# A graph network's last pass: which engine scales, shifts and divides by degree

### Which function is being tuned?

```python
def layer_3(x, src, dst, edge_type):            # R = 3 relations
    xs = x[src]
    msg = sum(where(edge_type == r, xs @ relation_weights[r], 0) for r in range(R))
    agg = segment_sum(msg, dst, N)
    deg = maximum(segment_sum(ones(E), dst, N), 1.0)
    h = x @ lin_w.T + lin_b + agg / deg[:, None]
    mu, var = mean(h), mean((h - mu) ** 2)      # over the features
    return ln_gamma * (h - mu) * rsqrt(var + eps) + ln_beta
x = layernorm(x + layer_3(x, src, dst, edge_type))
```

### What was edited?

The division by the degree leaves the last pass: a table of reciprocal in-degrees is written to DRAM at the start, the edge pass gathers one per edge by the edge's target (GpSimd), and VectorE multiplies the three type masks of a group by it. In the last pass the multiplication by gamma goes from GpSimd to VectorE, and GpSimd keeps the addition of beta to the state, now without a lag behind the transposes. `LOW` goes from 5 to 1, so ScalarE scales seven of eight nodes, and `LAG` from 3 to 2; the last stages come one step earlier.

```diff
--- before.py
+++ after.py
@@ -61,6 +61,8 @@
         Z0 = dram("layer0_sums", (NP + TRASH, D))
 
         CT = dram("degree_roots", (NP, 2))
+
+        RT = dram("degree_reciprocals", (NP, 2))
         A1, A2, A3 = (dram(f"edge_sums_{n}", (NP + TRASH, D)) for n in ("1a", "1b", "2"))
         Z = dram("edge_sums", (NP + TRASH, D))
         X = dram("node_state", (NP, D))
@@ -163,6 +165,8 @@
         cSD = sb("rsqrt_deg", [P, 2, NB * C])
         cS, cD = cSD[:, 0, :], cSD[:, 1, :]
         ctn = sb("degree_roots_by_node", [P, NB * G * 2])
+        rtn = carve(AF - NB * G * 2, NB * G * 2)[0]
+        rslot = sb("degree_reciprocal_of_target", [P, T * 2])
         cslot = sb("degree_roots_of_source", [P, T * 2])
         cDD = sb("recip_deg_dst", [P, NB * C])
         dg3, rd3 = (sb(n, [P, NB * C]) for n in ("deg_in", "recip_deg_in"))
@@ -296,17 +300,17 @@
         w3 = node_pass("y a v x_T xT_in proj scaled z_out msg")
         w4 = node_pass("v xz u sq ssq sd rs x_out x_T xT_in proj msg")
         p4 = node_pass("x_T xT_in proj z za v vs vs_T vs_in v_T vT_in stats", zs=3)
-        w5 = node_pass("hT leaky h_back ua chain3 var sd rs fin x_out")
-        p6 = node_pass("x_T xT_in gz proj sq ssq y gam xb ua stats sums squares var sd scale fin o_low o_out", xs=0)
+        w5 = node_pass("mask hT leaky h_back ua chain3 var sd rs fin x_out")
+        p6 = node_pass("x_T xT_in proj sq ssq y gam xb ua stats sums squares var sd scale fin o_low o_out", xs=0)
         state_in, slot_in, state_stored = sems("state_in", UE), sems("slot_rows_in", UE), sems("state_stored", UE)
-        LOW = 5
-        LAG = 3
+        LOW = 1
+        LAG = 2
         bn_chain = sem("bn_chain")
 
 
         SRC, DST = 0, 1
         KEYS = dict(e0=0, flags=1, w2=2, w3=3, w4=4, w5=5)
-        GATHERS = dict(x=0, c=1, e0=2, w2=3, w3=4, w4=5, p4=6)
+        GATHERS = dict(x=0, c=1, e0=2, w2=3, w3=4, w4=5, p4=6, w5=7)
         SCATTERS = dict(e0=0, w2=1, w3=2, w4=3, w5=4)
 
         LEAD = 3
@@ -378,6 +382,9 @@
             sp.wait_ge(roots_by_node, 2)
             sp.dma_start(CT[0:NB * B, :].rearrange("(b p g) i -> p b (g i)", p=P, g=G),
                          ctn[:, :].rearrange("p (b e) -> p b e", b=NB)).then_inc(roots_out, 16)
+            sp.wait_ge(roots_by_node, 4)
+            sp.dma_start(RT[0:NB * B, :].rearrange("(b p g) i -> p b (g i)", p=P, g=G),
+                         rtn[:, :].rearrange("p (b e) -> p b e", b=NB)).then_inc(roots_out, 16)
             load_steps(lambda b, s: load_x(b, s, xin, x_full, p0["x_T"], True, xin_in))
             after_p0(sp)
             after_edges(sp, "e0")
@@ -537,7 +544,7 @@
 
             def source_roots(t, s, live):
                 rows_in("c", CT[:, :], eidx[:, SRC, :], lambda k: cslot[:, (t * K + k) * 2:(t * K + k + 1) * 2], t, s)
-            pool.wait_ge(roots_out, 16)
+            pool.wait_ge(roots_out, 2 * 16)
             each(NG, 0, source_roots)
             after_p0(pool)
 
@@ -585,6 +592,9 @@
             after_p4(pool)
 
             def w5_body(t, s, live):
+                if live(t):
+                    wait(pool, w5["mask"], t - UE + 1)
+                    rows_in("w5", RT[:, :], eidx[:, DST, :], lambda k: rslot[:, (t * K + k) * 2:(t * K + k + 1) * 2], t, s)
                 b = t - DEPTH["w5"]
                 if live(b):
                     rows_out("w5", Z[:, :], DST, sca_row, b, (s - DEPTH["w5"]) % UE)
@@ -592,22 +602,10 @@
             after_w5(pool)
 
             def p6_body(t, s, live):
-                if live(t - 1):
-                    b, q = t - 1, (s - 1) % U
-                    pool.wait_ge(zin_in[q], nth(3, b, q))
-                    nc.gpsimd.tensor_tensor(g3(zin6[:, q, :]), g3(zin6[:, q, :]), per_node(rd3, b),
-                                            ALU.mult).then_inc(p6["gz"].sem, 1)
-                if live(t - 5):
-                    b, q = t - 5, (s - 5) % UL
-                    wait(pool, p6["y"], b + 1)
-                    nc.gpsimd.tensor_tensor(g3(y6[:, q, :]), g3(y6[:, q, :]), per_feature(g4B),
-                                            ALU.mult).then_inc(p6["gam"].sem, 1)
-                if live(t - 4):
-                    b, q = t - 4, (s - 4) % UL
-                    wait(pool, p6["x_T"], b + 1)
-                    nc.gpsimd.tensor_tensor(g3(xin6[:, q, :]), g3(xin6[:, q, :]), per_feature(e4B),
-                                            ALU.add).then_inc(p6["xb"].sem, 1)
-            each(NB, 5, p6_body)
+                wait(pool, p6["x_T"], t + 1)
+                nc.gpsimd.tensor_tensor(g3(xin6[:, s, :]), g3(xin6[:, s, :]), per_feature(e4B),
+                                        ALU.add).then_inc(p6["xb"].sem, 1)
+            each(NB, 0, p6_body)
 
         @block.scalar
         def _(act):
@@ -812,6 +810,7 @@
                 if live(t - 9):
                     b, q = t - 9, (s - 9) % M
                     act.wait_ge(rel_ps, b + 1)
+                    wait(act, w5["mask"], b + 1)
                     wait(act, grouped, SCATTERS["w5"] * NG + b - M + 1)
                     for k in range(K):
                         last = nc.scalar.activation(relmsg[:, q, k * D:(k + 1) * D], ps[:, 4 + k, 0:D], ACT.Copy,
@@ -874,8 +873,8 @@
                         last = nc.scalar.activation(y6[:, q, g * D:(g + 1) * D], pair(1 + i % 3)[:, g, :], ACT.Copy,
                                                     scale=both["rs"][:, r, g:g + 1])
                     last.then_inc(p6["y"].sem, 1)
-                if live(t - 8):
-                    b, q, o = t - 8, s % UL, s % U
+                if live(t - 7):
+                    b, q, o = t - 7, (s - 7) % UL, (s - 7) % U
                     r = (s - 5) % U
                     wait(act, p6["fin"], b + 1)
                     freed(act, x_stored, p6["xs"], b, o)
@@ -884,15 +883,15 @@
                                                     bias=both["shift"][:, r, G + g:G + g + 1],
                                                     scale=both["rs"][:, r, G + g:G + g + 1])
                     last.then_inc(p6["o_out"].sem, 1)
-                if live(t - 9):
-                    b, o = t - 9, (s - 9) % U
+                if live(t - 8):
+                    b, o = t - 8, (s - 8) % U
                     wait(act, p6["o_out"], b + 1)
                     wait(act, p6["o_low"], b + 1)
                     if b == NB - 1:
                         act.dma_start(out_last, xo6[0:LASTP, o, :]).then_inc(x_stored[o], 16)
                     else:
                         act.dma_start(out_full[b], xo6[:, o, :]).then_inc(x_stored[o], 16)
-            steps(act, NB, 9, p6_body, UL)
+            steps(act, NB, 8, p6_body, UL)
 
 
         @block.vector
@@ -973,7 +972,7 @@
             for h in range(2):
                 last = nc.vector.tensor_scalar(nodes(dg3, h), hist(DST, h), 1.0, None, ALU.max)
             link(last)
-            nc.vector.reciprocal(rd3[:, :], dg3[:, :])
+            link(nc.vector.reciprocal(rd3[:, :], dg3[:, :]))
             dve.wait_ge(scalar_at, ROOTS)
             nc.vector.reciprocal(nodes(cS), nodes(cS))
             nc.vector.reciprocal(nodes(cD), nodes(cD)).then_inc(vector_at, 1)
@@ -981,6 +980,9 @@
             by_node = ctn[:, :].rearrange("p (b g i) -> p b g i", g=G, i=2)
             for i, a in enumerate((cS, cD)):
                 nc.vector.tensor_copy(by_node[:, :, :, i], nodes(a)).then_inc(roots_by_node, 1)
+            by_node = rtn.rearrange("p (b g i) -> p b g i", g=G, i=2)
+            for i in range(2):
+                nc.vector.tensor_copy(by_node[:, :, :, i], nodes(rd3)).then_inc(roots_by_node, 1)
 
             def scatter_indices(i):
                 dve.wait_ge(lat_table, (i + 1) * NG)
@@ -1243,7 +1245,16 @@
                     wait(dve, w5["hT"], t - 1 + 1)
                     nc.vector.scalar_tensor_tensor(out=a, in0=a, scalar=0.01, in1=a, op0=ALU.mult,
                                                    op1=ALU.max).then_inc(w5["leaky"].sem, 1)
+                if live(t - 8):
+
+                    d, p = t - 8, (s - 8) % UE
+                    dve.wait_ge(gathered[p], group(GATHERS["w5"], d, p))
+                    part = rslot[:, :].rearrange("p (e i) -> p e i", i=2)[:, d * K:(d + 1) * K, 0]
+                    masks = typm[:, :, d * K:(d + 1) * K]
+                    nc.vector.tensor_tensor(masks, masks, part.unsqueeze(1).to_broadcast([P, R, K]),
+                                            ALU.mult).then_inc(w5["mask"].sem, 1)
                 if live(t - 9):
+                    wait(dve, w5["mask"], t - 9 + 1)
                     other_type(1)
                 if live(c):
                     wait(dve, w5["sd"], c + 1)
@@ -1286,12 +1297,12 @@
                     return live(i) or live(i - LAG)
 
                 i, r = t - 4, (s - 4) % U
-                b, m = t - 6, (s - 6) % UL
+                b, m = t - 5, (s - 5) % UL
                 q = (s - 3) % U
```

(24 more changed lines are left out.)

### Where does the old version spend its time?

One profiled execution on the slowest core, in us unless ns is written; L12 is line 12 of the kernel. 1 busy time (PEld: TensorE's weight loads), 2 busy tenths in 40 slices (PEclk: granted clock), 3 DMA queues, 4 the chain that ended last, 5 costly groups with the idle time before them and its releaser, 6 DMA issues. The chain is left out here.

```text
span 5972.3 us, 86094 instructions
## 1 busy us (share of the span) xinstructions
PE 3916.0 (66%) x26030; PEld 3331.8 (56%) x26030; DVE 5212.1 (87%) x10972; ACT 3359.7 (56%) x8144; POOL 4146.5 (69%) x2756
## 2 busy tenths in 40 slices
PE   6699852067777777745555588866777656555554
PEld 1198740057776677745555578865556544444443
DVE  8788685099997999978888789999999879999999
ACT  0033100089998777757767545558888744444444
POOL 6677778868887688867888889954454555555554
PEclk9899975589999999976666799988888977777777
DMA  7899999899999999989999999988888644444443
GB/s 278 275 386 368 371 308 240 211 351 382 382 382 321 301 311 312 313 273 339 353 342 353 289 344 365 366 319 257 256 252 252 181 142 134 131 134 130 134 128 104
DMA packets 596556, 1652.79 MB, mean 277 GB/s; under 512 B 98067, under 2 KB 250640, under 8 KB 596108
## 3 DMA queue, kind: packets, MB, share of 16 engines
q1 hardware_dynamic: 326458, 1197.64, 55.3%
q0 software_dynamic: 185024, 141.65, 14.4%
q10 hardware_dynamic: 84626, 308.14, 13.8%
HBM read 887.30 MB, written 759.79 MB: 276 GB/s over the span
## 5 line engine op out<-in xcount | busy, mean ns | idle before, releaser
L1373 PE MATMUL ps<-ident,big 128*128 128x128 f32 x6664 | 979.2, 300 | 1069.9 <-ACT big L867 457.0
L1373 PEld LDWEIGHTS ps<-ident,big 128*128 128x128 f32 x6664 | 845.1, 156 | 1114.5 <-issue 1091.1
L525 POOL DMA_INDIRECT edge_sums<-scatter_rows,scatter_index x392 | 740.5, 1889 | 494.4 <-ACT scatter_rows L624 388.3
L1381 PE MATMUL ps<-weight,big 128*128 128x128 f32 x7840 | 998.0, 282 | 82.7 <-DVE big L1185 71.6
L1381 PEld LDWEIGHTS ps<-weight,big 128*128 128x128 f32 x7840 | 943.6, 197 | 123.3 <-issue 121.7
L1399 PE MATMUL ps<-ident,edges_key 128*128 128x128 f32 x1176 | 283.2, 329 | 614.6 <-DVE same_target L1070 517.2
L1298 DVE TENSOR_SCALAR big<-big,rs,shift 128x128 f32<-128x128 f32 x490 | 661.4, 1397 | 0.0
L603 POOL TENSOR_TENSOR big<-big,row_gam 128x1024 f32<-128x1024 f32 x98 | 230.2, 2349 | 522.1 <-ACT big L874 522.1
L1446 PE MATMUL ps<-big,same_target 128*128 128x128 f32 x2352 | 477.7, 321 | 137.2 <-ACT scatter_rows L624 134.4
L1449 PE MATMUL ps<-scatter_rows,same_target 128*128 128x128 f32 x3104 | 566.6, 314 | 0.0
L1399 PEld LDWEIGHTS ps<-ident,edges_key 128*128 128x128 f32 x1176 | 144.4, 156 | 741.2 <-DVE same_target L1070 598.2
(11 more groups left out here) (191 smaller groups left out, 11035.8 us busy)
## 6 DMA issues: line engine op xcount, KB each, us to landing
big<-state SPq DMA_DIRECT2D x294, 640.0 KB, 7.2
state<-big SPq DMA_DIRECT2D x196, 640.0 KB, 7.8
edge_sums<-zeros ACTq DMA_DIRECT2D x196, 512.0 KB
big<-edge_sums SPq DMA_DIRECT2D x196, 512.0 KB, 5.3
big<-in_x_dram SPq DMA_DIRECT2D x194, 512.0 KB, 7.6
projected_1a<-big SPq DMA_DIRECT2D x98, 640.0 KB
big<-projected_1a SPq DMA_DIRECT2D x98, 640.0 KB, 8.9
projected_1b<-big SPq DMA_DIRECT2D x98, 640.0 KB
```

The source lines that it names most:

```text
L525: nc.gpsimd.indirect_dma_start(out=table, out_offset=bass.IndirectOffsetOnAxis(ap=sidxt[:, i, e:e + 1], axis=0), in_=tile(t, s, k), in_off ...
L1373: last = nc.tensor.transpose(out[:, g - cols[0], :], a[:, g * D:(g + 1) * D], ident[:, :])
L1381: last = nc.tensor.matmul(out[:, g, :], a[:, g * D:(g + 1) * D], weight[:, :], start=True, stop=True)
```

### How long did it take before?

| What | Value |
|---|---|
| Time, median of 3 runs | 6014.41 us (5984.36 to 6030.33) |
| The profiled execution, its span | 5974.07 us, 5972.3 us |
| Busy share of the span: VectorE, GpSimd, TensorE, ScalarE | 87%, 69%, 66%, 56% |
| Batch of the last pass (from one batch's root at 5500.60 to the next at 5512.59) | 11.99 us |
| Last pass, 5200 to 5400 us: VectorE, TensorE, GpSimd, ScalarE busy | 192.04, 116.32, 107.21, 90.88 us |
| The same 200 us: granted TensorE clock, share of the DMA engines | 0.78, 0.42 |
| Last pass: mean of one output scaling on VectorE, on ScalarE | 1461 ns, 552 ns |

### Did it help?

The edit saved 5.1% of the run time.

The changed kernel takes 5697.23 us (median of 10 runs, 5657.44 to 5736.42) against 5987.70 us for the kernel before in the same job (median of 10 runs). The ratio is 0.9494, 95% interval 0.9448 to 0.9539. The profiled execution has a span of 5710.4 us.

What follows compares the result with a forecast made beforehand. The prediction took VectorE, held by GpSimd, to bound the last pass, with a ScalarE and TensorE loop near behind. From 6014 us, 302 saved there and 28 added by edge pass and start gave 5740 us, range 5620 to 5860.

Steps and rivals of the forecast that it cites:

- The main cause: Last pass: GpSimd's three operations, not VectorE's own work, hold VectorE for about 5.5 us of each 11.98 us batch.
- The batch: Last pass: a batch falls from 11.98 us to 8.9 us, saving 98 x 3.1 = 302 us.
- a hold of VectorE: Last pass: the 2.35 us operation left on GpSimd may hold VectorE up to 2 us, some 8.5 us a batch.
- The loop of TensorE and ScalarE: Last pass: square and copy, 2.0 us, then transposes and projection, 5.8 to 7.85 us, make 7.8 to 9.9 us.
- the two limits: Last pass: VectorE with its hold, some 8.5 us a batch, and the ScalarE and TensorE loop, 7.8 to 9.9 us.
- The edge pass: Edge pass before the last pass: the new mask multiply on busy VectorE is paid in full, about 20 us.
- The rival that would have made it slower: Edge pass: gathers make GpSimd the limit, 11 us a batch instead of 7.7, costing 320 us; slower had chance 0.03.
- The start: Start of the kernel: the second table of degrees adds about 8 us.
- The sum: Whole kernel: 6014 - 302 + 28 = 5740 us.

### Why the prediction held, and which of its sizes were off

**The main cause: VectorE was held by GpSimd.** The prediction read from the kernel before that four scalings last 6.78 us because GpSimd's three operations run, and that a free one takes 0.33 us. That was right and is shown: with those three operations cut to an eighth of their width, and all five scalings left on VectorE, the scalings' mean fell from 1461 to 396 ns, a batch from 11.99 to 7.39 us, and the kernel to 5600.18 us, 0.9265 of before. Read singly, three of the four were held, one by each GpSimd operation; the fourth ran free behind the last, whose end at 5511.39 lies 0.33 us before the stretch's end. The Trainium skill, page "SBUF — State Buffer", section "Who interferes with whom", tells of a pair of ports that VectorE and GpSimd share, which GpSimd's operations and certain kinds of VectorE's take for a whole instruction, whichever starts first. The traces agree, though no row shows the ports: a scaling that began 0.09 us after GpSimd's addition took 2.38 us and ended with it, one that was done before the addition began took 0.34 us, and a GpSimd addition that began (at 5064.47 us in the changed kernel) 0.58 us before the end of a VectorE addition took 2.79 us in place of 2.35.

**The two parts of the change.** Putting only four scalings on ScalarE, with GpSimd's three operations kept, gave a ratio of 0.9824 (0.9715 to 0.9932), and the last pass fell from 1191.0 to 1124.5 us: a subtraction and an addition of eight values then waited in the scalings' place, 2.2 to 2.3 us each. Relieving GpSimd of two operations with five scalings kept, and the rest of the change in place, gave 0.9677 (0.9621 to 0.9733) and a last pass of 976.0 us. Together they gave 0.9494 and 868.3 us. So all but the scalings' move is worth 215.0 us of the 322.7 us (what the new order and the shorter `LAG` do in it is not shown), the scalings 66.5 us alone and 107.7 us once GpSimd is relieved; 107.7 / 98 is 1.10 us a batch, close to four free scalings, which follow one another at 0.26 us.

**The batch: 8.9 us forecast, 8.57 us measured, from 11.99 us (read as 11.98).** The operation left on GpSimd was counted as a hold of VectorE of up to 2 us in every batch. It costs that in only part of them. In two successive batches of the changed kernel's timeline it added 2.04 us to the scaling in one, where ScalarE's next square began 1.25 us after the projection that it needs had ended. In the other it added 0.67 us to a small subtraction, which cost nothing, as the square waited another 1.30 us for the projection. With that operation cut to an eighth, a batch took 7.39 us on average.

**The loop of TensorE and ScalarE was priced too high at the full clock.** The loop is square and copy on ScalarE, then transposes and projection on TensorE. The latter were taken as 5.8 us and the loop as 7.8 us. With the addition of beta cut to an eighth they took 4.99 us, from 5306.35 to 5311.34, and the loop 7.11 us, and it set the pace of most batches there. This term put the lower end of the forecast's batch, 7.8 us, too high. In the changed kernel the same transposes and projection took 5.00 us in one of the two batches above and 6.63 us in the other, where the granted clock was 0.50 for the first 3 us. So 8.57 us is a mix of batches set by the held scaling and batches set by this loop at a lower clock; that 8.9 us, taken between the two limits with one of them too dear, came near it is partly luck.

**The edge pass: about 20 us forecast, 5.6 us measured.** The step that failed is that the new multiplication of the type masks is paid in full because VectorE is busy for 197.96 of 200 us. It takes 159 ns (76 of them are 12.1 us), which over 98 batches would be 15.6 us. From the pass's first load to the next pass's, the kernel before took 795.1 us and the changed one 800.7 us. Three kernels without the multiply took 794.9 to 795.4 us and three with it 800.6 to 800.7 us, so the 5.6 us is firm. Small VectorE operations that follow one another overlap in the trace by about 0.08 us (records of 0.17 us start 0.09 us apart), so a record's length overstates what it adds; whether that is the whole difference was not tried.

**The rival that would have made it slower did not come.** It had two gathers a batch making GpSimd the limit of the edge pass, 11 us a batch, and the kernel near 6035 us (its terms, 5740 - 20 + 320, give 6040 us). GpSimd is busy 131.88 of 200 us there with them, and the pass is 5.6 us longer.

**The start.** The second table was priced at 8 us; the part up to the first load of the first layer's sums took 10.7 us more.

**The sum.** Forecast: -302 + 28 = -274 us. Between the profiled executions: -322.7 + 5.6 + 10.7 = -306.4 us, and the medians of the runs differ by 290.5 us. Of the 43 us by which 5740 us lies above 5697.23 us, 27 us come from the kernel before: 6014.41 us in the three runs that the sum starts from, 5987.70 us in ten. An unchanged pass of the second layer varies between executions, 699.1 us in one and 752.9 to 761.6 us in five others, so a few tens of us in a pair of spans are no part of the change.

### What carries over to other kernels?

Where a short VectorE operation has a long mean, compare its shortest instance with it, and lay its end beside the ends of GpSimd's instructions: if they coincide, the way to shorten it is to move or shrink GpSimd's work, and moving the VectorE operation away alone mostly lets the next one wait in its place. An engine with spare time is no free place for an elementwise operation if its running holds the engine that sets the pace. What VectorE pays for a GpSimd operation depends on what it has to do just then: here the same scaling took 0.34 us when it began 0.38 us ahead of the addition, and 2.38 us when it began 0.09 us behind.

### What did the runs show that was not expected?

Beside a GpSimd addition of 2.35 us, eight statistics took 1.64 us, and 1.63 us with GpSimd idle (the changed kernel with five scalings on VectorE); an addition with both operands in SBUF and only eight values lasted up to 2.32 us. So in these traces what was held is told by the kind of operation, not by its size.

TensorE's clock had a part in it too. In the changed kernel's two batches above TensorE was idle 3.3 us ahead of transposes that took 1.94 us, and 2.1 us ahead of those that took 1.07 us; the clock granted over the pass was 0.90. With beta narrowed it was idle 2.12 us ahead of them in the batches read, they took 1.06 us, the clock was 0.97, and 56 of 67 batches took 7.1 us. That the hold lowers the clock by way of this idle time was not tested, and not every batch fits it: in one of the changed kernel's (from 5063.32 us) transposes behind 3.31 us of idle time took 1.06 us. What part of the 1.2 us between 8.57 and 7.39 us is the clock's and what part the hold's was not separated by a run.
